# Two weight loads of the opening, issued from ScalarE's DMA queue instead of SyncE's

## The chip, the cores and the metric

The kernel runs on all 8 cores of one Trainium2 chip. Each core has its own run of the same program on its own graphs, and the cores exchange nothing. The metric is the device time of the slowest core, in microseconds (us), as the median over runs.

## What is computed

A batch of 128 graphs of 128 nodes with 256 features each goes through four layers, each followed by a residual addition and a layer norm. Each core takes 16 graphs. Only the first layer matters for the change: an attention over 8 heads whose queries, keys and values come from one product of x with the weights `W_qkv`.

```python
qkv = (x @ W_qkv).reshape(B, N, HEADS, 3, DIM_HEAD)
q, k, v = (jnp.transpose(qkv[..., i, :], (0, 2, 1, 3)) for i in range(3))
dots = jnp.einsum('bhid,bhjd->bhij', q, k) * scale
...
attn = jax.nn.softmax(dots, axis=-1) * LA
attn = attn + LG * adj + LD * jnp.exp(-dist)
out = jnp.einsum('bhij,bhjd->bhid', attn, v)
out = jnp.transpose(out, (0, 2, 1, 3)).reshape(B, N, HEADS * DIM_HEAD)
return out @ W_out + b_out
```

In this program `adj` and `dist` are the same input, and the mask is all ones in the data drawn, though the kernel reads it.

## The kernel before

**Products in halves.** x and the weights are float32. For the projections each is scaled by its largest magnitude and split into two float16 halves (`hi` and `lo`), and a projection is three passes of TensorE per slab (`split_product`, L88). So before a projection can start, the operand has to be measured: VectorE takes the largest magnitude per partition (`magnitude_x` L493, `magnitude_w` L577), TensorE turns that column into rows (`Spread.turn`, L140), VectorE takes the largest of all (`Spread.take`, L148) and works out the scale and its inverse. Then ScalarE writes the `hi` half (`copy_x_hi` L391, `copy_w_hi` L439) and VectorE the `lo` half (`copy_x_lo` L539, `copy_w_lo` L600). V's weights are measured by ScalarE instead, by a sum of magnitudes (`sum_v`, L444).

**The order of the opening** is written out by hand, one list for each engine, and each engine works through its list in order:

- VectorE (`vector_start`): magnitudes of x's first block, its scale, magnitudes of Q, `lo` of x, scale of Q, magnitudes of K, `lo` of Q's first half, scale of K, three more `lo` pieces, then x's second block.
- TensorE (`tensor_start`): turns for x, Q and K with products on the identity between them (`warm_up`, L748), and only then the first projection (`QA`), then `QB`, the turned mask, `KA`, `KB`, the turn for V and the first scores. The first projection stands behind the turn of K's magnitudes, so it waits for K to be measured.
- ScalarE (`scalar_start`): `hi` of x, four pieces of `hi` of Q and K, the copy of the first projection, `sum_v`, the exponential of the first adjacency block (`exp_of_adj`, L414), and on.
- GpSimd: constants and identity, mask tables, the first gate, and x plus bias (`add_bias`, L318), which waits for the output weights, for they share a semaphore with the bias.

**The loads.** All loads go out of SyncE's queue. `Layer0.sync` (from L272) issues, in this order: first block of x (`xt[0]`, 256 KB), weights of Q (512 KB), two small mask loads, weights of K (512 KB), weights of V (512 KB), second block of x (256 KB), mask rows (256 KB, the same 2 KB for every partition), adjacency of two graphs (128 KB), bias, half of x in its other layout (1 MB), the output weights (512 KB) and two more blocks of x. After it come the loads of layers 1, 2 and 3. A partition gets 2 KB of a block of x and 4 KB of the weights of one of Q, K and V. Each load has a semaphore of its own (`xt_loaded`, `w_loaded[Q, K, V]`), and no load waits for a computation at the start. Nothing but the loads is in SyncE's queue there.

Once the opening is over, the slots of all four layers follow one another in each engine's list, and TensorE's list is the long one.

Of the kernel before, what the change touches and what calls it, by code (L numbers as in the profile page):

```python
# [25 lines left out]
G = BATCH // CORES  # L26
# [150 lines left out]
Q, K, V = range(3)  # L177
# [39 lines left out]
class Layer0:  # L217
# [54 lines left out]
    def sync(self, sp):  # L272
        sh, d = self.sh, self.sh.dram
        sp.dma_start(self.xt[:, 0], d["xt"][0]).then_inc(self.xt_loaded[0], 16)
        for i in range(3):
            sp.dma_start(self.w_raw[:, i], d["w_qkv"][:, i]).then_inc(self.w_loaded[i], 16)
            if i == 0:

                for s in range(2):
                    sp.dma_start(self.mask_u8[64 * s:64 * s + G, :], d["nodemask"]).then_inc(self.mask_loaded, 16)  # L280
        sp.dma_start(self.xt[:, 1], d["xt"][1]).then_inc(self.xt_loaded[1], 16)
        sp.dma_start(self.mask_rows_u8[:], d["nodemask"].unsqueeze(0).to_broadcast([N, G, N])).then_inc(self.mask_rows_loaded, 16)
        sp.dma_start(sh.adj[:, 0:2, :], d["adj"][:, 0:2, :]).then_inc(self.adj_loaded[0], 16)
        sp.dma_start(self.b_out[:], d["b_out"].unsqueeze(0).to_broadcast([128, D])).then_inc(self.out_loaded, 16)
        sp.dma_start(sh.x[:, 0:G // 2, :], d["x"][:, 0:G // 2, :]).then_inc(sh.x_loaded[0], 16)
        sp.dma_start(self.w_out[:], d["w_out"]).then_inc(self.out_loaded, 16)
        sp.dma_start(self.xt[:, 2], d["xt"][2]).then_inc(self.xt_loaded[2], 16)
        sp.dma_start(self.xt[:, 3], d["xt"][3]).then_inc(self.xt_loaded[3], 16)
# [152 lines left out]
    def sum_v(self, act):  # L441

        act.wait_ge(self.w_loaded[V], 16)
        self.nc.scalar.activation(self.w_hi[:, V].bitcast(BF16), self.w_raw[:, V], ACT.Abs, accum_out=self.w_most[:, V:V + 1]).then_inc(self.v_summed, 1)  # L444

    def scalar_start(self, act):
        self.copy_x_hi(act, 0)
        for part, columns in WEIGHT_ORDER[:4]:
            self.copy_w_hi(act, part, columns)
        self.copy_piece(act, 0, QA)  # L450
        self.sum_v(act)
        self.exp_of_adj(act, 0)
        self.copy_piece(act, 0, QB)
        self.copy_piece(act, 0, KA)
        self.copy_x_hi(act, 1)
        self.copy_piece(act, 0, KB)
        self.copy_w_hi(act, *WEIGHT_ORDER[4])
        self.exp_scores(act, 0, 0)
        self.copy_piece(act, 1, QA)
        self.exp_scores(act, 0, 1)  # L460
        self.copy_piece(act, 1, KA)
        self.copy_piece(act, 0, V0)
# [1268 lines left out]
```

## Time and profile before

| | |
|---|---|
| time, median of 3 runs | 295.47 us (294.24 to 296.68) |
| profiled execution, span of the slowest core (core 3) | 292.0 us |
| spans of the eight cores | 288.5 to 292.0 us |
| TensorE busy | 261.9 us (90%) |
| VectorE busy | 236.5 us (81%) |
| ScalarE busy | 209.9 us (72%) |
| GpSimd busy | 146.5 us (50%) |
| moved by DMA, core 3 | 20.47 MB |

The span goes from the first to the last instruction of a core in one profiled execution; the time of a run holds a little more, some 3.5 us here between the span and the median. Engines are PE (TensorE matmul), PEld (its weight loads), DVE (VectorE), ACT (ScalarE), POOL (GpSimd) and SP (SyncE); a q behind a name is the engine's sequencer, which issues the transfers. Shares of the DMA engines are a mean over the core's 16 and can go slightly over 1. A transfer's row shows its issue; what lands when is seen by who waits for it and in the times from issue to landing.

### The profile page before, as it was taken

The page shows a single profiled execution, that of the slowest core. Times are in us where ns is not written, and L with a number is a line of the kernel's source. Part 1 is how long each engine was busy: PE and PEld are TensorE (multiplying, and loading weights), DVE is VectorE, ACT ScalarE, POOL GpSimd, SP SyncE. Part 2 cuts the span into 40 slices and gives each one's busy share as a digit, 9 for nine tenths or more (in the row PEclk, how much of TensorE's full clock was granted, in tenths as well). Part 3 has the DMA queues.
Part 4 walks back from the last instruction along what each step waited for, and adds up shares of the span by engine and source line. Part 5 has one row for each costly group of instructions (what it writes and reads, how often), then busy time and mean ns, then how long its engine had stood idle before and what let it go on. Part 6 is the DMA issues. An engine that isn't in the chain of part 4 may idle for free.

```text
span 292.0 us, 6335 instructions; the slowest of 8 cores (288.5 to 292.0 us)
## 1 busy us (share of the span) xinstructions
PE 261.9 (90%) x1924; PEld 192.0 (66%) x1924; DVE 236.5 (81%) x738; ACT 209.9 (72%) x617; POOL 146.5 (50%) x279
## 2 busy tenths in 40 slices
PE   6697999999999999999987999998999999667860
PEld 6584778777787777877765665545666667445640
DVE  2968789697897988888888389996898997989883
ACT  2586877777687677776876347778778886687864
POOL 1160242633527435173385754448366656176874
PEclk9999999999999999999999899999999999999996
DMA  6899997000000000000011413332131121312413
GB/s 178 203 336 207 203 182 298 1 2 1 3 0 2 2 1 2 1 2 0 10 30 36 74 37 72 72 74 51 37 61 36 37 47 37 65 38 47 133 66 117
DMA packets 31170, 20.47 MB, mean 70 GB/s; under 512 B 26144, under 2 KB 27296, under 8 KB 30752
## 3 DMA queue, kind: packets, MB, share of 16 engines
q1 hardware_dynamic: 31136, 20.06, 29.0%
q8 instruction: 16, 0.26, 0.3%
q14 instruction: 18, 0.15, 0.2%
HBM read 11.67 MB, written 2.10 MB: 47 GB/s over the span
## 4 chain that ended last, share of the span: by engine, by line
issue 35%; POOLq 21%; POOL 18%; PE 14%; DMA 5%; DVE 3%; SPq 2%; ACT 2%; ACTq 0%; DVEq 0%
PE bank L88 9%; DMA a_w_out<-in_w_out 5%; POOLq L844 4%; POOL s_x L353 4%; POOLq L350 4%; POOL a_xb L318 3%; POOL a_w_raw L1368 3%; POOL n_y L1400 2%; PE bank L1275 2%; POOLq L352 2%; PE bank L1281 2%; POOLq L332 2%; POOLq L348 2%; POOL n_shift L846 2%; POOLq L336 2%
## 5 line engine op out<-in xcount | busy, mean ns | idle before, releaser
L421 ACT ACTIVATE bank<-bank,a_negmax 128x128 f32<-128x128 f32 x128 | 44.1, 352 | 17.1 <-DVE a_negmax L544 17.0
L556 DVE SCALAR_TENSOR_TENSOR a_prob<-bank,a_weight,a_gate 128x128 f32<-128x128 f32 x128 | 36.0, 344 | 1.1
L331 POOL TENSOR_TENSOR a_gate<-a_exp_adj,s_adj 128x256 f32<-128x256 f32 x8 | 6.6, 825 | 57.3 <-ACT a_exp_adj L414 57.3
L88 PE MATMUL bank<-a_xt_hi,a_w_hi 128*128 128x256 f16 x128 | 35.1, 274 | 0.0
L88 PE MATMUL bank<-a_xt_lo,a_w_hi 128*128 128x256 f16 x128 | 34.9, 273 | 0.0
L88 PE MATMUL bank<-a_xt_hi,a_w_lo 128*128 128x256 f16 x128 | 34.9, 273 | 0.0
L742 PE MATMUL bank<-a_w_out,a_ctx_t 128*128 128x256 f32 x128 | 32.2, 397 | 0.0
L421 ACT ACTIVATION_READ_ACCUMULATOR bank<-bank,a_negmax 128x1 f32 x128 | 27.8, 217 | 0.0
L742 PEld LDWEIGHTS bank<-a_w_out,a_ctx_t 128*128 128x128 f32 x128 | 24.6, 202 | 3.6
L852 ACT ACTIVATE s_x<-n_y,n_shift,n_rstd 128x256 f32<-128x256 f32 x41 | 24.1, 591 | 3.7 <-POOL n_shift L846 3.6
L544 DVE TENSOR_REDUCE a_negmax<-bank 128x4 f32<-128x512 f32 x32 | 20.6, 684 | 6.1 <-PE bank L704 5.7
L715 PE MATMUL bank<-s_ident,a_prob 128*128 128x128 f32 x128 | 19.8, 277 | 3.9 <-DVE a_prob L556 3.9
L840 POOL TENSOR_TENSOR n_rstd<-n_veps,s_minus_half 128x2 f32<-128x2 f32 (+1 forms) x25 | 19.5, 782 | 4.3 <-issue 0.9
L827 DVE BATCH_NORM_STATS2 n_stats<-n_y 128x6 f32<-128x256 f32 x48 | 20.3, 422 | 1.2 <-POOL n_y L1400 0.7
L715 PEld LDWEIGHTS bank<-s_ident,a_prob 128*128 128x128 f32 x128 | 15.2, 142 | 8.0 <-DVE a_prob L556 5.4
L1553 PE MATMUL bank<-a_xt,d_e_att 128*128 128x256 f32 x32 | 11.1, 429 | 10.0 <-DVE a_xt L1478 7.5
L915 DVE TENSOR_TENSOR f_halves<-s_x,f_halves 128x512 f16<-128x512 f32 x24 | 18.5, 771 | 1.2 <-ACT f_halves L908 1.0
L429 ACT COPY a_prob_t<-bank 128x512 f32<-128x512 f32 x32 | 18.6, 584 | 0.7 <-PE bank L715 0.7
L1012 ACT ACTIVATE b_xw<-bank,b_w_scale 128x512 f32<-128x512 f32 x16 | 11.0, 689 | 10.9 <-PE bank L88 10.6
L728 PE MATMUL bank<-a_prob_t,a_v 128*64 128x128 f32 x256 | 17.5, 279 | 0.0
L704 PEld LDWEIGHTS bank<-a_k_t,a_q_t 64*128 64x128 f32 x256 | 17.0, 189 | 0.4
L406 ACT ACTIVATE a_k_t<-bank,a_back 128x512 f32<-128x512 f32 x16 | 11.1, 694 | 8.4 <-PE bank L88 8.3
(199 smaller groups left out, 782.1 us busy)
## 6 DMA issues: line engine op xcount, KB each, us to landing
a_xt<-in_xt SPq DMA_DIRECT2D x8, 256.0 KB, 15.5
s_x<-in_x SPq DMA_DIRECT2D x2, 1024.0 KB, 15.3
result<-s_x SPq DMA_DIRECT2D x7, 256.0 KB, 2.1
a_w_raw<-in_w_qkv SPq DMA_DIRECT2D x3, 512.0 KB, 6.1
s_adj_t<-in_adj_t SPq DMA_DIRECT2D x1, 1024.0 KB, 19.9
s_adj<-in_adj SPq DMA_DIRECT2D x1, 896.0 KB, 16.9
a_w_out<-in_w_out SPq DMA_DIRECT2D x1, 512.0 KB, 13.9
b_w_in<-in_w SPq DMA_DIRECT2D x1, 512.0 KB, 15.6
```

Source lines behind the costliest of these rows:

```text
L88: last = nc.tensor.matmul(dst, left[a][kt], right[b][kt], start=i == 0, stop=i == len(passes) - 1)
L421: last = nc.scalar.activation(block, block, ACT.Exp, bias=self.negmax[s][:, c:c + 1], accum_out=self.rowsum[s][:, c:c + 1])
L429: self.nc.scalar.copy(self.prob_t[s][:].rearrange("p c n -> p (c n)"), self.ps_prob_t[s][:]).then_inc(self.turned_sb, 1)
L544: self.nc.vector.tensor_reduce(self.negmax[s][:], self.ps_score[s][:].rearrange("p (c n) -> p c n", c=HEAD_PAIRS), op=ALU.max, axis=AX.X, ...
L556: last = nc.vector.scalar_tensor_tensor(out=self.prob[s][:, c, :], in0=self.ps_score[s][:, c * N:(c + 1) * N], scalar=self.weight[s][:, c: ...
L715: last = nc.tensor.transpose(self.ps_prob_t[s][:, c * N:(c + 1) * N], self.prob[s][:, c, :], self.sh.ident[:])
L728: last = nc.tensor.matmul(self.ps_ctx[64 * s:64 * s + 64, c * N:(c + 1) * N], self.v[m % 2][:, gg, first:first + DH], self.prob_t[s][:, c, ...
L742: last = nc.tensor.matmul(self.ps_out[:, 0:D], self.ctx_t[:, c, :], self.w_out[:, c, :], start=c == 0, stop=c == HEAD_PAIRS - 1)
L827: return chain.mark(self.nc.vector.bn_stats(self.stats[n % self.DEPTH][:], self.y[n % self.DEPTH][:]))
L840: root = nc.gpsimd.tensor_tensor(self.rstd[:, columns], self.veps[:, columns], self.sh.minus_half[:, 0:count], ALU.pow)
L852: self.nc.scalar.activation(self.sh.x[:, n % G, :], self.y[i][:], ACT.Identity, bias=self.shift[:, i:i + 1], scale=self.rstd[:, i:i + 1]). ...
L915: self.nc.vector.tensor_tensor(self.halves[k % 2][:, :, 1, :], nodes, self.halves[k % 2][:, :, 0, :], ALU.subtract).then_inc(self.lo_done, 1)
```

## The change

The loads of the weights of Q and V leave SyncE's queue. ScalarE's queue issues them, Q first, ahead of everything else in ScalarE's list. SyncE's queue keeps the other loads in their order: first block of x, K, the two mask loads, second block of x and on. The semaphores, their waits and all computation stay as they are.

```diff
     def sync(self, sp):
         sh, d = self.sh, self.sh.dram
         sp.dma_start(self.xt[:, 0], d["xt"][0]).then_inc(self.xt_loaded[0], 16)
-        for i in range(3):
-            sp.dma_start(self.w_raw[:, i], d["w_qkv"][:, i]).then_inc(self.w_loaded[i], 16)
-            if i == 0:
-
-                for s in range(2):
-                    sp.dma_start(self.mask_u8[64 * s:64 * s + G, :], d["nodemask"]).then_inc(self.mask_loaded, 16)
+        sp.dma_start(self.w_raw[:, K], d["w_qkv"][:, K]).then_inc(self.w_loaded[K], 16)
+        for s in range(2):
+            sp.dma_start(self.mask_u8[64 * s:64 * s + G, :], d["nodemask"]).then_inc(self.mask_loaded, 16)
         sp.dma_start(self.xt[:, 1], d["xt"][1]).then_inc(self.xt_loaded[1], 16)
...
+    def load_weights(self, act):
+
+        for i in (Q, V):
+            act.dma_start(self.w_raw[:, i], self.sh.dram["w_qkv"][:, i]).then_inc(self.w_loaded[i], 16)
+
     def scalar_start(self, act):
+        self.load_weights(act)
         self.copy_x_hi(act, 0)
```

## Rows read from the trace of the kernel before

**Rows 1.** The page: TensorE's busy time, and the granted clock in 40 slices.
```profile
PE 261.9 (90%) x1924; PEld 192.0 (66%) x1924; DVE 236.5 (81%) x738; ACT 209.9 (72%) x617; POOL 146.5 (50%) x279
...
PEclk9999999999999999999999899999999999999996
```

**Rows 2.** Window 40 to 80, core 3: PE, PEld, DVE, ACT, POOL busy, clock, DMA share, GB/s.
```profile
40.00:80.00 40.00, 40.00 (x356) 31.39 (x352) 33.13 (x99) 28.94 (x95) 16.80 (x29) 1.00 0.24 76
```

**Rows 3.** Spans of three cores, and their mean granted clock.
```profile
core 0: 291.9 us, clock 0.984
...
core 3: 292.0 us, clock 0.985
core 4: 291.7 us, clock 0.991
```

**Rows 4.** Timeline, core 3, SyncE's queue: start, duration, line, transfer, count.
```profile
0.72 0.40 SPq L274 DMA_DIRECT2D a_xt<-in_xt  x1
1.19 0.42 SPq L276 DMA_DIRECT2D a_w_raw<-in_w_qkv  x1
1.66 0.88 SPq L280 DMA_DIRECT2D a_mask_u<-in_nodemask  x2
2.58 0.89 SPq L276 DMA_DIRECT2D a_w_raw<-in_w_qkv  x2
```

**Rows 5.** Timeline of the opening, core 3; in brackets idle time before and its releaser.
```profile
0.72 1.28 ACT L391 ACT_TABLE_LOAD   x1 [0.72 <-PEq L1725]
...
3.73 0.69 DVE L493 TENSOR_REDUCE a_x_most<-a_xt 128x1 f32<-128x512 f32 x1 [3.73 <-DMA a_xt<-in_xt]
...
5.69 0.72 ACT L391 ACTIVATE a_xt_hi<-a_xt,a_x_inverse 128x512 f16<-128x512 f32 x1 [3.69 <-DVE a_x_inverse L528]
...
6.99 1.22 DVE L577 TENSOR_REDUCE a_w_most<-a_w_raw 128x1 f32<-128x1024 f32 x1 [1.33 <-DMA a_w_raw<-in_w_qkv]
...
9.67 1.21 DVE L577 TENSOR_REDUCE a_w_most<-a_w_raw 128x1 f32<-128x1024 f32 x1
...
11.69 0.27 PE L88 MATMUL bank<-a_xt_hi,a_w_hi 128*128 128x256 f16 x1
...
13.98 1.04 ACT L444 ACTIVATE a_w_hi<-a_w_raw 128x1024 bf16<-128x1024 f32 x1
```

**Rows 6.** Timeline of the opening, core 0, VectorE: magnitudes of x, Q, K.
```profile
3.66 0.69 DVE L493 TENSOR_REDUCE a_x_most<-a_xt 128x1 f32<-128x512 f32 x1 [3.66 <-DMA a_xt<-in_xt]
...
5.51 1.20 DVE L577 TENSOR_REDUCE a_w_most<-a_w_raw 128x1 f32<-128x1024 f32 x1
...
8.95 1.22 DVE L577 TENSOR_REDUCE a_w_most<-a_w_raw 128x1 f32<-128x1024 f32 x1 [0.70 <-DMA a_w_raw<-in_w_qkv]
```

**Rows 7.** Windows of one microsecond, core 3; the columns are those of rows 2.
```profile
1.00:2.00 1.00, 0.31 (x1) 0.31 (x2) 0.00 (x0) 1.00 (x1) 0.61 (x3) 1.00 0.04 10
2.00:3.00 1.00, 1.00 (x6) 1.00 (x6) 0.00 (x0) 0.01 (x1) 0.00 (x0) 1.00 0.67 229
...
4.00:5.00 1.00, 0.73 (x4) 0.54 (x4) 0.43 (x2) 0.00 (x0) 0.00 (x0) 1.00 0.99 111
...
7.00:8.00 1.00, 0.00 (x0) 0.00 (x0) 1.00 (x1) 0.00 (x0) 0.35 (x2) 1.00 0.93 332
```

**Rows 8.** DMA view, core 3, window 0 to 8: packets by size.
```profile
DMA packets 551, 1.54 MB, mean 193 GB/s; under 512 B 111, under 2 KB 111, under 8 KB 551
```

**Rows 9.** Tile view of the weights of Q, K, V, core 3: issue to landing.
```profile
DMA to landing us min/median/max: 5.8/6.1/7.1
```

**Rows 10.** The same view on core 0.
```profile
DMA to landing us min/median/max: 3.9/6.4/7.7
```

**Rows 11.** Timeline, core 4, ScalarE: the exponential of the first adjacency block.
```profile
16.64 0.42 ACT L414 ACTIVATE a_exp_adj<-s_adj 128x256 f32<-128x256 f32 x1 [2.36 <-DMA s_adj<-in_adj]
```

**Rows 12.** Timeline, core 3: x plus bias, and the first use of the output weights.
```profile
20.52 1.26 POOL L318 TENSOR_TENSOR a_xb<-s_x,a_b_out 128x512 f32<-128x512 f32 x1 [1.27 <-DMA a_w_out<-in_w_out]
...
35.97 1.65 PEld L742 LDWEIGHTS bank<-a_w_out,a_ctx_t 128*128 128x128 f32 x8
```

## The prediction

> **What bounds the kernel now.** I read four views. The page comes first: TensorE is busy for 90% of the span at a clock granted in full almost throughout [rows 1]. A window in the middle, 40 to 80 us, has TensorE busy for all of its 40.00 us [rows 2]. So once the opening is over the kernel runs at the pace of a full in-order engine, and what the opening loses or wins is carried to the end about one for one. The second view is the table of cores: the time is that of the slowest, and cores 3, 0 and 4 end within 0.3 us of each other, at 292.0, 291.9 and 291.7 us [rows 3]. So one core that gains doesn't help, and one that loses shows at once. The third is the timeline of the opening. On core 3 VectorE waits until 3.73 us for the first block of x and then, from 5.66 us on, another 1.33 us for Q's weights [rows 5]. It starts K's magnitudes at 9.67 us without a wait, and TensorE starts its first projection at 11.69, which is 2.02 us behind that [rows 5]; its queue has the turn of K's magnitudes ahead of the projection of Q, so it is the magnitudes of K that set it. On core 0 the same chain looks different: Q is there when x is done (5.51 us), and it is K's weights that are waited for, 0.70 us, until 8.95 [rows 6]. The fourth view is the DMA engines by the microsecond: from 2 us on they are about fully used (0.67 in the first full microsecond, then 0.99 and 0.93), though they move between 111 and 332 GB/s [rows 7]. The opening is bound by arrivals, in the order x, Q, K, and the DMA engines that bring them are already full.
>
> **The change, part by part.** It computes nothing new and moves the same bytes. It takes two issues out of SyncE's queue and puts them at the head of ScalarE's.
>
> Issue times. Q is issued at 1.19 us now, K and V, the fifth and sixth transfers of the queue, start at 2.58 us as a pair of 0.89 us [rows 4]. Afterwards Q goes out of ScalarE's queue at about 0.72 us, where that engine now starts its table load [rows 5], which is 0.47 us earlier; V follows at some 1.2 instead of 3.04. K goes out right behind x at 1.19, 1.39 us earlier, and all that stands behind V in SyncE's queue (second block of x, mask rows, adj, bias, x, output weights and on) goes out one issue (0.47 us) earlier for Q and one for V, together about 0.9 us.
>
> ScalarE. Two issues of 0.42 to 0.45 us [rows 4] push its table load of 1.28 us from 0.72 to about 1.6, so it ends near 2.9; its first operation on x starts at 5.69 us [rows 5], once x has been measured, so this costs 0. Without that cover it would be 0.9 us. If instead the table load stays ahead of the issues, Q is issued at 2.0 us, 0.8 us later than now; that bound is used below.
>
> x. The first block of x now has the DMA engines for itself, since it is first in the only queue. Its data flow from about 2.0 us (share 0.04 in the microsecond before [rows 7]) to its landing at 3.73, 1.7 us for 256 KB. In two queues Q runs beside it. No row of before shows two queues of loads at once, so the cost is bounded: from below nothing (x at 3.73), from above x comes with the last byte of Q, 6.99 us on core 3 [rows 5]. I take equal halves of the engines: x needs twice its 1.7 us and lands at 2.0 + 3.4 = 5.4 us. Q doesn't lose by this, as it was behind all of x before; x and Q are done at the same 768 KB either way.
> The row on packets [rows 8] has 551 packets for 1.54 MB, so 440 of them are large, some 3.5 KB each: a block of x reaches the engines in many pieces and can be interleaved with Q. The Trainium skill, page DMA: Bandwidth & Descriptors, section Queues, rings and completion order, says that each DMA engine goes round robin between the queues that hold work, a packet at a time. By that rule x (2 KB per partition) beside Q (4 KB) would end with Q, near 7 us instead of 5.4.
>
> VectorE takes 1.93 us from x's landing to Q's magnitudes (3.73 to 5.66), and 2.68 us from there to K's (6.99 to 9.67) [rows 5]. Core 3: 5.4 + 1.93 = 7.3, against 6.99: 0.3 us late; K's magnitudes at 10.0 against 9.67.
>
> K. It must have landed by then. Now K lands at 8.7 us on core 3 (2.58 + 6.1) and V at 10.1 (3.04 + 7.1) [rows 9]. After the change K and V stand each behind 512 KB or more in their own queue and share the engines, so K ends between its old landing and V's. Two things pull the other way: K is no longer behind the two mask transfers, and a thin stretch of 111 GB/s [rows 7] between the end of Q and K can be filled by the other queue. Core 3 is safe either way (10.1 at worst, 0.4 us). Core 0 isn't: x 2.0 + 2 x 1.66 = 5.3; Q's magnitudes at 5.3 + 1.85 (3.66 to 5.51) = 7.2; K's at 9.9 if K is there. K lands between 8.95 and V's 3.04 + 7.7 = 10.7 [rows 6, 10]; I take 10.2, in the upper half since the engines are full, so the start moves from 8.95 to 10.2, 1.25 us.
>
> V. ScalarE first reads it at 13.98 us [rows 5]; it lands by 10.1 to 10.7 now and no later afterwards: 0.
>
> The rest of SyncE's queue. Where the engines are full, an issue 0.9 us earlier brings no byte earlier, for as many bytes are ahead. On core 4 ScalarE waits 2.36 us for adj, until 16.64 us [rows 11]; adj's 128 KB stand behind the same 2.4 MB as before, so it lands then, and core 4 can be late by up to 2.3 us in its first projection for nothing: it stays at 291.7. The output weights have landed by 20.52 us, when GpSimd starts what it waits for them with, and go into TensorE first at 35.97 us [rows 12]: 0.
> The Trainium skill, same page, section Issuing engines are not separate DMA queues, says that issuing from several engines saves only the sequencer's issue time. The trace agrees as far as it can, since the engines show shares of 0.99 from one queue; by that rule the change is worth at most the 0.47 us of Q's issue and loses nothing.
>
> Clock. It stays at 1.00 (the 2.4 GHz level) in the opening, even in a microsecond in which TensorE does nothing, 7 to 8 us [rows 7]; I take it that another microsecond of idling costs only itself.
>
> Sum: core 3 292.0 + 0.3 = 292.3; core 0 291.9 + 1.25 = 293.15; core 4 291.7. The slowest is then 293.15, which is 1.15 us more than 292.0. The median of the runs, 295.47 us, stands 3.5 us above the profiled span; with the same 3.5 the time is 296.6 us.
>
> **Rivals.**
> A, K overtakes Q. ScalarE's queue gets going late (the table load stays first, Q issued at 2.0), or it gets less than half; K, issued at 1.19, then runs beside Q or ahead of it, and Q lands where K did, 8.7 us. Then K's magnitudes start at 8.7 + 2.68 = 11.4: core 3 1.7 us late, core 0 11.4 - 8.95 = 2.4 us late, ending at 294.3. Time 295.47 + 2.3 = 297.8. The same size comes out if x lands only with Q at 6.99: 6.99 + 1.93 + 2.68 = 11.6 on core 3, 1.9 us, 297.4. For it speaks that a row of Q in one partition is twice as long as one of x (4 against 2 KB); against it that Q and x are issued at the same time, which leaves x at worst where Q lands. This second form is what the round robin that the Trainium skill describes (same page, Queues, rings and completion order) would make of it.
> B, nothing moves. The engines take the transfers in the order of issue, x is hardly touched, and only issue time is saved, which full engines don't turn into bytes: core 3 between 0 and -0.4, core 0 waits for K as before: 295.3 (295.0 to 295.9). This is also the case in which the change doesn't do what it says. For it: Q is first needed 1.9 us behind x and is issued only 0.47 earlier.
> C, faster. x keeps its place (3.73), the second queue fills the thin stretches [rows 7], Q is there by 5.66 on core 3 and K by 8.2 everywhere. Then K's magnitudes start at 5.66 + 2.68 = 8.3 instead of 9.67 on core 3 (gain 1.3), 8.2 instead of 8.95 on core 0 (0.75); core 4 gains nothing, it hangs on adj, unless adj comes earlier too. The slowest then is core 4 at 291.7 or core 0 at 291.15: 0.3 to 0.85 us, time 294.6 to 295.2. It decides for itself from x landing below 5.0 us on core 3 and K below 8.9 on core 0. Against it: a share of 0.99 leaves little to fill.
>
> **How the numbers follow.** Forecast 0.45, A 0.24, B 0.18, C 0.13. The likeliest gives 296.6. The range takes in A's 297.8 with some of the spread between runs (294.24 to 296.68), and B and most of C downwards: 294.7 to 298.2. All cases lie within 2.95 us of 295.47, which is the 1% that a measurement of this kernel can tell from no change: same 0.90. Only A with the spread of runs on top is slower by more, 0.07; faster by more needs something that no row shows, 0.03.
>
> **What would show it.** Right: on core 3 the magnitudes of x start at 5 to 6 us instead of 3.73; Q's at 7 to 8 with no wait for a DMA just before; on core 0 K's start past 9.8; the first projection at about 12.0; two hardware queues with load traffic in the list. A: VectorE waits for Q until past 8 us. B: all starts within 0.3 us of the rows here. C: the first projection below 11 us on core 3. Wrong altogether: a granted clock below 1.00 in the opening, or adj later than 16.6 us on several cores, so that ScalarE waits there.

## The result, and the profile after

Over 20 runs of each the kernel before has a median of 295.13 us and the changed one 296.89 us. The ratio is 1.0057, with a 95% interval of 1.0036 to 1.0078: the change costs 1.7 us (1.1 to 2.3). Some runs of most kernels are in a slower state, in which one die shows a lower granted clock (331.77 us before and 332.80 after are among the 20), and every ratio here leaves them out. The page of the changed kernel, profiled on core 4, the slowest there:

```profile
span 294.3 us, 6335 instructions; the slowest of 8 cores (291.0 to 294.3 us)
...
PE 263.1 (89%) x1924; PEld 192.8 (66%) x1924; DVE 237.6 (81%) x738; ACT 209.6 (71%) x617; POOL 146.1 (50%) x279
...
PEclk9999999999999999999999799999999999999996
...
q1 hardware_dynamic: 30848, 19.02, 26.1%
q10 hardware_dynamic: 288, 1.05, 1.5%
```

Beside the page before [rows 1] the engines do the same work: the counts are equal and the busy times within 1.2 us. New is q10, the second hardware queue, with the 1.05 MB of Q and V: the change does what it says. The timeline of the opening on core 0, the counterpart of [rows 4, 5, 6]:

```profile
0.72 0.39 SPq L274 DMA_DIRECT2D a_xt<-in_xt  x1
0.73 0.89 ACTq L446 DMA_DIRECT2D a_w_raw<-in_w_qkv  x2
1.18 0.42 SPq L275 DMA_DIRECT2D a_w_raw<-in_w_qkv  x1
...
1.66 1.28 ACT L388 ACT_TABLE_LOAD   x1 [1.66 <-PEq L1728]
...
7.68 0.69 DVE L496 TENSOR_REDUCE a_x_most<-a_xt 128x1 f32<-128x512 f32 x1 [7.68 <-DMA a_xt<-in_xt]
...
9.53 1.20 DVE L580 TENSOR_REDUCE a_w_most<-a_w_raw 128x1 f32<-128x1024 f32 x1
...
12.20 1.21 DVE L580 TENSOR_REDUCE a_w_most<-a_w_raw 128x1 f32<-128x1024 f32 x1
...
14.21 0.27 PE L88 MATMUL bank<-a_xt_hi,a_w_hi 128*128 128x256 f16 x1
```

Both queues issue at once, at 0.72 and 0.73 us, and the table load ends at 2.94, far ahead of its first use. But x, which landed at 3.66 us [rows 6], lands at 7.68. Q's magnitudes follow 1.85 us later and K's 2.67 us after those, neither with a wait in brackets: x alone sets the chain on this core. The first projection is at 14.21 us. On core 3 x comes at 7.26 and the first projection at 13.91, against 3.73 and 11.69 [rows 5]:

```profile
7.26 0.69 DVE L496 TENSOR_REDUCE a_x_most<-a_xt 128x1 f32<-128x512 f32 x1 [7.26 <-DMA a_xt<-in_xt]
...
13.91 0.27 PE L88 MATMUL bank<-a_xt_hi,a_w_hi 128*128 128x256 f16 x1
```

Why x is late is in the DMA view of core 4 for 3 to 4 us; the columns of a queue are packets, MB and its share of the 16 engines:

```profile
DMA packets 78, 0.24 MB, mean 240 GB/s; under 512 B 0, under 2 KB 0, under 8 KB 78
...
q10 hardware_dynamic: 39, 0.16, 61.5%
q1 hardware_dynamic: 39, 0.08, 20.9%
```

Each queue moved 39 packets, but Q's carry 4 KB and x's 2 KB. So in this microsecond x doesn't get half of the engines' bytes beside Q, it gets a third; at that share, when x's 256 KB are through, so are Q's 512. On the other seven cores the two counts are within a tenth of each other in the same microsecond, at 37 to 62 packets per queue.

The spans of the cores named in [rows 3]:

```profile
core 0: 293.3 us, clock 0.991
...
core 3: 293.0 us, clock 0.989
core 4: 294.3 us, clock 0.986
```

### The profile page after: what moved, and what is told of

The parts are those of the page before. It is cut to its first block, busy times and chain, and to the rows that moved or that the text cites. A ratio compares the mean times of both kernels' runs of the same rounds, so it can differ in the third digit from the quotient of the medians.

```text
span 294.3 us, 6335 instructions; the slowest of 8 cores (291.0 to 294.3 us)
## 1 busy us (share of the span) xinstructions
PE 263.1 (89%) x1924; PEld 192.8 (66%) x1924; DVE 237.6 (81%) x738; ACT 209.6 (71%) x617; POOL 146.1 (50%) x279
## 3 DMA queue, kind: packets, MB, share of 16 engines
q10 hardware_dynamic: 288, 1.05, 1.5%
## 4 chain that ended last, share of the span: by engine, by line
issue 36%; POOLq 21%; POOL 18%; PE 14%; DVE 6%; DMA 2%; ACT 2%; ACTq 0%; DVEq 0%
PE bank L88 9%; POOLq L847 4%; POOL s_x L350 4%; POOLq L347 4%; POOL a_xb L315 3%; POOL a_w_raw L1371 3%; POOL n_y L1403 2%; PE bank L1278 2%; POOLq L329 2%; POOLq L349 2%; POOLq L333 2%; PE bank L1284 2%; POOLq L345 2%; DMA a_xt<-in_xt 2%; POOL n_shift L849 2%
## 5 line engine op out<-in xcount | busy, mean ns | idle before, releaser
L707 PE MATMUL bank<-a_k_t,a_q_t 64*128 64x128 f32 x256 | 16.9, 272 | 0.0
```

Source lines behind the costliest of these rows:

```text
L707: last = nc.tensor.matmul(self.ps_score[s][:, c * N:(c + 1) * N], self.q_t[m % 2][half(s), c, nodes], self.k_t[m % 2][half(s), c, nodes], ...
```

## The experiments

Eleven kernels were run. Each has one profiled execution, and the time of e2 rests on three runs, those of e5, e6, e9 and e10 on two each. In the table, "x" is the start of x's magnitudes (L493 before), "first" and "second" the mean over the earlier and the later core of each pair of neighbours (0 and 1, 2 and 3, and so on), Q and K the starts of their magnitudes, "projection" the first product with x, all means over the eight cores of the profiled execution, in us. The ratio is to the kernel before, with its 95% interval.

| kernel | x | first | second | Q | K | projection | ratio |
|---|---|---|---|---|---|---|---|
| before | 3.62 | 3.50 | 3.73 | 6.03 | 9.05 | 11.09 | 1 |
| changed | 6.47 | 5.59 | 7.34 | 8.32 | 11.03 | 13.08 | 1.0057 (1.0036 to 1.0078) |
| e1 only Q moved | 6.76 | 5.87 | 7.66 | 8.61 | 11.28 | 13.31 | 1.0052 (1.0027 to 1.0076) |
| e2 only V moved | 5.98 | 5.35 | 6.61 | 8.67 | 11.58 | 13.85 | 1.0073 (1.0039 to 1.0108) |
| e3 one queue, Q before x | 5.88 | 5.45 | 6.30 | 7.72 | 10.38 | 12.43 | 1.0037 (1.0015 to 1.0059) |
| e4 masks moved | 3.74 | 3.58 | 3.90 | 6.97 | 9.66 | 11.77 | 1.0036 (0.9999 to 1.0073) |
| e5 Q in rows of 2 KB | 5.93 | 4.95 | 6.90 | 8.38 | 11.05 | 13.18 | none |
| e6 Q, V wait for x | 3.58 | 3.40 | 3.75 | 12.39 | 15.07 | 17.37 | 1.0232 (1.0130 to 1.0333) |
| e7 only x moved | 6.06 | 5.57 | 6.55 | 7.91 | 10.57 | 12.60 | 1.0035 (1.0011 to 1.0058) |
| e8 masks late | 3.61 | 3.41 | 3.81 | 6.57 | 9.25 | 11.40 | 0.9987 (0.9953 to 1.0021) |
| e9 K waits for x | 6.87 | 5.94 | 7.80 | 8.72 | 11.50 | 13.53 | 1.0092 (1.0059 to 1.0125) |
| e10 K, V wait for x | 6.21 | 5.85 | 6.58 | 8.06 | 12.09 | 14.20 | 1.0181 (1.0146 to 1.0217) |
| e11 masks late, adj early | 3.64 | 3.50 | 3.79 | 6.64 | 9.32 | 11.53 | 1.0031 (0.9998 to 1.0064) |

**e1: Q alone in ScalarE's queue** (against the changed kernel).

```diff
         sp.dma_start(self.w_raw[:, K], d["w_qkv"][:, K]).then_inc(self.w_loaded[K], 16)
         for s in range(2):
             sp.dma_start(self.mask_u8[64 * s:64 * s + G, :], d["nodemask"]).then_inc(self.mask_loaded, 16)
+        sp.dma_start(self.w_raw[:, V], d["w_qkv"][:, V]).then_inc(self.w_loaded[V], 16)
...
-        for i in (Q, V):
+        for i in (Q,):
             act.dma_start(self.w_raw[:, i], self.sh.dram["w_qkv"][:, i]).then_inc(self.w_loaded[i], 16)
```

> Only Q goes to ScalarE's queue; V stays in SyncE's queue behind K. Theory T (Q's bytes beside x's make x late, and all follows x): x's magnitudes start at 5.2 to 7.7 us over the cores as in the changed kernel (3.5 to 3.8 before), Q's 1.85 us behind, first projection 12.1 to 14.2, time 1.3 to 2.1 us above the kernel before. Rival R1 (it is V beside K that makes K late, and K the first projection): K now has its queue's full share once Q is in, so the loss is at most half, under 0.9 us. Rival R2 (any load in a second queue costs, whatever its size): the same as T here.

Measured: x at 5.62 to 8.08 us, the loss 0.52%, 1.5 us. With V back in its old queue nothing gets better, so V beside K (R1) isn't what costs.

**e2: V alone in ScalarE's queue** (against the kernel before, its loop written out; so are e3, e7, e4, e8 and e11).

```diff
         sp.dma_start(self.w_raw[:, Q], d["w_qkv"][:, Q]).then_inc(self.w_loaded[Q], 16)
         for s in range(2):
             sp.dma_start(self.mask_u8[64 * s:64 * s + G, :], d["nodemask"]).then_inc(self.mask_loaded, 16)
         sp.dma_start(self.w_raw[:, K], d["w_qkv"][:, K]).then_inc(self.w_loaded[K], 16)
-        sp.dma_start(self.w_raw[:, V], d["w_qkv"][:, V]).then_inc(self.w_loaded[V], 16)
...
     def scalar_start(self, act):
+        act.dma_start(self.w_raw[:, V], self.sh.dram["w_qkv"][:, V]).then_inc(self.w_loaded[V], 16)
```

> Only V goes to ScalarE's queue, Q stays behind x in SyncE's. T: V's 512 KB run beside x, so x's magnitudes start at 5.2 to 7.7 us; Q is behind x and lands late too, 7.5 to 9, so VectorE waits for Q as well; first projection at 12.5 to 14.5, time 1.5 to 2.5 us above the kernel before, though Q's own place is unchanged. R1: V beside K only: x at 3.6, K late by up to 1.7 us, time up to 1.2 above. A rival by which only Q's move harms: no loss, within 0.4 us.

Measured: the loss is 0.73%, 2.2 us. V is first read past 14 us, and still its place costs. Core 5, magnitudes of Q:

```profile
8.71 1.22 DVE L576 TENSOR_REDUCE a_w_most<-a_w_raw 128x1 f32<-128x1024 f32 x1 [1.45 <-DMA a_w_raw<-in_w_qkv]
```

x came at 5.33 us there, and then Q was waited for by another 1.45 us: it stands behind x in its own queue, and V's bytes went past both. A load that nobody needs early is as harmful beside x as one that is needed next. The first projection comes even later than in e1, at a mean of 13.85 against 13.31 us, since Q isn't through when x is; in time the two intervals overlap.

**e3: one queue, Q ahead of x.**

```diff
-        sp.dma_start(self.xt[:, 0], d["xt"][0]).then_inc(self.xt_loaded[0], 16)
         sp.dma_start(self.w_raw[:, Q], d["w_qkv"][:, Q]).then_inc(self.w_loaded[Q], 16)
+        sp.dma_start(self.xt[:, 0], d["xt"][0]).then_inc(self.xt_loaded[0], 16)
         for s in range(2):
             sp.dma_start(self.mask_u8[64 * s:64 * s + G, :], d["nodemask"]).then_inc(self.mask_loaded, 16)
```

> One queue only, as before, but Q is issued ahead of x. T (what matters is how many bytes the engines move before x's last): x has 768 KB up to its end, so its magnitudes start at 5.0 to 6.5 us, Q's 1.85 us behind without a wait, first projection 11.8 to 13.0, time 0.8 to 1.8 us above the kernel before. R2 (two queues at once cost more than the bytes): x lands distinctly earlier than in the changed kernel, mean under 5.5 us against 6.5 there, and the loss is under 1.0 us.

Measured: 0.37%, 1.1 us, with x at 5.25 to 6.46 us, mean 5.88. The two lines of core 0 are the changed kernel's picture again, x late and Q there without a wait, from one queue:

```profile
6.46 0.69 DVE L492 TENSOR_REDUCE a_x_most<-a_xt 128x1 f32<-128x512 f32 x1 [6.46 <-DMA a_xt<-in_xt]
8.30 1.20 DVE L576 TENSOR_REDUCE a_w_most<-a_w_raw 128x1 f32<-128x1024 f32 x1
```

So most of the delay is the 512 KB ahead of x's last byte: 2.26 us of x's 2.85. The rest, 0.6 us in x's mean, lies with the later core of each pair (7.34 against 6.30 us); the earlier ones are level (5.59 against 5.45). The intervals of the two ratios overlap, so in time it isn't settled.

**e7: x alone in ScalarE's queue.**

```diff
-        sp.dma_start(self.xt[:, 0], d["xt"][0]).then_inc(self.xt_loaded[0], 16)
         sp.dma_start(self.w_raw[:, Q], d["w_qkv"][:, Q]).then_inc(self.w_loaded[Q], 16)
...
     def scalar_start(self, act):
+        act.dma_start(self.xt[:, 0], self.sh.dram["xt"][0]).then_inc(self.xt_loaded[0], 16)
```

> Only x's first block goes to ScalarE's queue; SyncE's has Q, masks, K, V in their order before. T2: nothing depends on which of the two queues holds which; x in 2 KB rows beside Q in 4 KB rows lands with Q as in the changed kernel, its magnitudes start at a mean of 6.0 to 6.9 us, Q's 1.85 us behind without a wait, 1.2 to 2.0 us above the kernel before. Rival (ScalarE's queue is slower or starts later than SyncE's, so what is in it lands late): x's mean above 7.3 us. Rival (it has precedence): x under 5 us and no loss.

Measured: x at a mean of 6.06 us and a loss of 0.35%, 1.0 us, a little under what was expected. x has no precedence in either queue, and which queue holds which moves its mean by 0.4 us, most of it on the later cores (6.55 against 7.34). On core 3, from 3 to 4 us, the queues stand at 39 packets with 0.16 MB (Q, now q1) and 34 with 0.07 MB (x, now q10):

```profile
q1 hardware_dynamic: 39, 0.16, 73.0%
q10 hardware_dynamic: 34, 0.07, 19.7%
```

**e5: Q in rows as short as x's.**

```diff
-        for i in (Q, V):
-            act.dma_start(self.w_raw[:, i], self.sh.dram["w_qkv"][:, i]).then_inc(self.w_loaded[i], 16)
+        for kt in range(KT):
+            act.dma_start(self.w_raw[:, Q, kt], self.sh.dram["w_qkv"][:, Q, kt]).then_inc(self.w_loaded[Q], 16)
+        act.dma_start(self.w_raw[:, V], self.sh.dram["w_qkv"][:, V]).then_inc(self.w_loaded[V], 16)
...
     def magnitude_w(self, dve, i):
-        dve.wait_ge(self.w_loaded[i], 16)
+        dve.wait_ge(self.w_loaded[i], 32 if i == Q else 16)
```

> The changed kernel, but ScalarE's queue loads Q as two loads of 256 KB with rows of 2 KB, as long as x's, then V. Theory T2 (the engines alternate between the two queues packet by packet, so x, in 2 KB rows, waits for twice its own bytes of Q in 4 KB rows): now x waits only for as many bytes as its own, 512 KB instead of 768 in all, and its magnitudes start at a mean of 4.3 to 5.3 us over the cores, against 6.5 in the changed kernel. The second half of Q then alternates with K's rows of 4 KB and gets a third of the bytes, so Q lands at 8 to 9 us and VectorE waits for it by 1 to 3 us: no gain in time, 1.3 to 2.5 us above the kernel before. Rival (x's delay is that of having a second queue in use, or a fair share by bytes): x stays at a mean of 6 to 7 us.

Measured: the DMA view of core 3 from 2 to 3 us shows equal packets that now carry equal bytes:

```profile
q1 hardware_dynamic: 49, 0.10, 35.6%
q10 hardware_dynamic: 48, 0.10, 33.9%
```

x, though, did what was expected on four cores only, 4.80 to 5.12 us; on the other four it came at 6.81 to 7.00, and its mean of 5.93 misses the 4.3 to 5.3 given. The row length sets the shares where both queues are busy, but it isn't all that sets x's landing. Its time is 296.42 us in both runs, without an interval; Q was waited for on five of the eight cores, so no gain was to be had.

**e9 and e10: what splits the cores in two groups.** Both start from the changed kernel; e9 has the first part of the diff, e10 both.

```diff
         sp.dma_start(self.xt[:, 0], d["xt"][0]).then_inc(self.xt_loaded[0], 16)
+        sp.wait_ge(self.xt_loaded[0], 16)
         sp.dma_start(self.w_raw[:, K], d["w_qkv"][:, K]).then_inc(self.w_loaded[K], 16)
...
         for i in (Q, V):
+            if i == V:
+                act.wait_ge(self.xt_loaded[0], 16)
```

> The changed kernel, but SyncE's queue waits for x's first block to land before it issues K and all behind it; ScalarE's queue has Q and V from the start. Open is why x's magnitudes start in two groups of cores in the changed kernel, at 5.2 to 5.9 and at 6.9 to 7.7 us. T3 (alternation with Q brings x to 5.2 to 5.9; the late group is x's last packets standing behind a thin stretch of the engines that is there anyway near 5 us, before the change too): the two groups stay, mean 6 to 7. Rival (what is issued behind x in SyncE's queue holds its last packets up): one group, all eight cores at 5.9 us or earlier. Under both, K is issued at 6 to 7 us, lands past 11 and is waited for, so the time is 2 us or more above the kernel before.

> As the run before, but V too is issued only when x has landed, so up to then x and Q alone are in flight, 768 KB in two queues. T3: both groups again, latest cores near 7 us, as the thin stretch doesn't come from the transfers behind. Rival (it takes more outstanding transfers than these two to hold x up): all cores at 5.9 us or earlier. K and V land late, the time is 2 us or more above the kernel before.

Measured: both groups stay, in e9 at 5.8 to 6.1 and 7.2 to 8.2 us, in e10 at 5.5 to 5.9 and 6.7 to 6.9. So what stands behind x and Q doesn't make the groups. It isn't without effect: from e9 to e10, where V is held back as well, the later cores come 1.2 us earlier in the mean (7.80 to 6.58), and on core 0 of e9, from 7 to 8 us, the last packets of x trickle in on q1 while V streams past them:

```profile
q10 hardware_dynamic: 71, 0.25, 64.9%
q1 hardware_dynamic: 4, 0.01, 1.6%
```

At the end of x the two queues are thus no longer level. But e7 has V behind Q too, and its later cores are at 6.55, so how much V adds stays open. Of e9's expectation one part failed: K, issued only when x had landed, was waited for on one core alone, by 0.86 us.

The table shows what goes with the groups: in the changed kernel the late cores are 0, 3, 4 and 6, one of each pair of neighbours, and the same holds for x in e1, e2, e3, e5, e7 and e9 and for Q's magnitudes in the kernel before (cores 1, 3, 5 and 6). It doesn't hold for x in e10, where cores 0 and 1 are both late (6.91 and 6.85 us) and 4 and 5 both early (5.57 and 5.85). What the engines move does split by pairs there: from 3 to 4 us cores 0, 2, 5 and 6 show 197 to 250 GB/s and their neighbours 326 to 393. Which of the two is late changes from kernel to kernel. The gap between them is 0.23 us where x is alone in front, 0.85 in e3 and 1.75 in the changed kernel, both with 768 KB up to x's end, and 0.72 in e10, where nothing stands behind these. The Trainium skill, page HBM Reference, section Specifications (TRN2), says that the two cores of a domain share its bandwidth; the traces fit this, with one of two neighbours served faster instead of both equally, but no run here loaded on one core of a pair alone, so that it is the memory is argued and not shown.

A landing is also the last of its packets, not the mean. The DMA view of core 1 in e10, from 4 to 5, 5 to 6 and 6 to 7 us, and the start of x's magnitudes there:

```profile
DMA packets 70, 0.14 MB, mean 139 GB/s; under 512 B 22, under 2 KB 22, under 8 KB 70
...
DMA packets 10, 0.00 MB, mean 4 GB/s; under 512 B 8, under 2 KB 8, under 8 KB 10
...
DMA packets 3, 0.00 MB, mean 2 GB/s; under 512 B 2, under 2 KB 2, under 8 KB 3
```
```profile
6.85 0.69 DVE L499 TENSOR_REDUCE a_x_most<-a_xt 128x1 f32<-128x512 f32 x1 [6.85 <-DMA a_xt<-in_xt]
```

Nearly all of the bytes of x and Q are in by 5 us, and x's magnitudes start at 6.85, as the last of some dozen stragglers, most of them under 512 bytes, come in. The thin stretch near 5 us, seen before the change as 111 GB/s [rows 7], is there on some cores of most kernels of this study, and nothing here explains it.

**e6: ScalarE's loads wait for x.**

```diff
+        act.wait_ge(self.xt_loaded[0], 16)
         for i in (Q, V):
             act.dma_start(self.w_raw[:, i], self.sh.dram["w_qkv"][:, i]).then_inc(self.w_loaded[i], 16)
```

> The changed kernel, but ScalarE waits for x's first block to land before it issues Q and V. T: x has the engines for itself and K only, which is behind it: its magnitudes start at 3.4 to 3.8 us as before the change. Q, issued at about 3.7 us, then has half of the packets beside K's and what follows and lands at 8 to 9.5 us; VectorE waits for it by 2.5 to 4 us, first projection 12.7 to 14.2 us, 1.5 to 2.5 us above the kernel before. So a late x is not needed for the loss if Q is late. Rival (the loss of the change is x alone, and Q beside K is harmless): Q lands by 7 us and the loss is under 0.7 us.

Measured: x is back at 3.33 to 3.86 us, but the loss is 2.3%, 6.8 us, far past the 1.5 to 2.5 expected. Core 0, ScalarE's issue and the magnitudes of Q:

```profile
3.75 0.95 ACTq L447 DMA_DIRECT2D a_w_raw<-in_w_qkv  x2
...
13.16 1.22 DVE L581 TENSOR_REDUCE a_w_most<-a_w_raw 128x1 f32<-128x1024 f32 x1 [7.48 <-DMA a_w_raw<-in_w_qkv]
```

Q takes 9.4 us from issue. The DMA view of this core says where: in 5 to 7 us only q1 has packets, and q10 shows its first 28 in 7 to 9 us.

```profile
q1 hardware_dynamic: 315, 0.52, 77.8%
...
q1 hardware_dynamic: 141, 0.19, 55.0%
q10 hardware_dynamic: 28, 0.11, 14.9%
```

A queue that joins late, beside one with much already issued, doesn't get every other packet at once; cores 1, 5 and 7 show its first packets in 6 to 7 us, the others later, and why is open. The step that failed in the expectation is thus Q's landing: it was put at 8 to 9.5 us, and Q's magnitudes start at 11.6 to 13.2. They start 6.4 us later in the mean than before the change (12.39 against 6.03), which is about the whole loss.

Something else happens in that wait. The windows of core 4, of two microseconds (TensorE first, the granted clock third from last):

```profile
8.00:10.00 2.00, 0.00 (x0) 0.00 (x0) 0.00 (x0) 0.00 (x0) 0.41 (x2) 1.00 0.92 251
10.00:12.00 2.00, 0.00 (x0) 0.00 (x0) 0.00 (x0) 0.00 (x0) 0.00 (x0) 0.56 0.82 132
12.00:14.00 2.00, 0.00 (x0) 0.00 (x0) 0.83 (x1) 0.00 (x0) 0.00 (x0) 0.50 0.63 183
...
20.00:22.00 2.00, 2.00 (x17) 1.58 (x15) 1.19 (x2) 1.15 (x2) 0.00 (x0) 0.88 1.03 338
22.00:24.00 2.00, 2.00 (x20) 1.75 (x19) 0.41 (x3) 1.72 (x5) 0.90 (x2) 1.00 1.02 344
```

TensorE had nothing to do from 7 to 14 us; the granted clock fell from 1.00, the 2.4 GHz level, to 0.50, the 1.2 GHz level, and stayed there until about 20 us, with TensorE at work again from 14 us on. It fell so on seven of the eight cores. On core 3 TensorE stood idle just as long, from 7.1 to 14.4 us, and the clock stayed at 1.00:

```profile
10.00:12.00 2.00, 0.00 (x0) 0.00 (x0) 0.00 (x0) 0.00 (x0) 0.00 (x0) 1.00 1.04 311
12.00:14.00 2.00, 0.00 (x0) 0.00 (x0) 0.82 (x1) 0.00 (x0) 0.00 (x0) 1.00 1.06 376
```

The first scores start at 24.91 us on that core, and on cores 0 and 4, which take up work at the same 14.4 us and had the clock fall, at 24.81 and 26.13. By this comparison the clock cost between nothing and 1.2 us up to there; the loss is Q's lateness. In the changed kernel TensorE stood idle too, from 4.2 to 8.4 us on core 0, and the clock stayed at 1.00.

**e4: the masks in ScalarE's queue; e8: the masks behind V.** Both are attempts at a kernel better than either. The diff is e8's; e4 has the two mask loads at the head of `scalar_start`, on `act`, instead of behind V.

```diff
         sp.dma_start(self.w_raw[:, Q], d["w_qkv"][:, Q]).then_inc(self.w_loaded[Q], 16)
-        for s in range(2):
-            sp.dma_start(self.mask_u8[64 * s:64 * s + G, :], d["nodemask"]).then_inc(self.mask_loaded, 16)
         sp.dma_start(self.w_raw[:, K], d["w_qkv"][:, K]).then_inc(self.w_loaded[K], 16)
         sp.dma_start(self.w_raw[:, V], d["w_qkv"][:, V]).then_inc(self.w_loaded[V], 16)
+        for s in range(2):
+            sp.dma_start(self.mask_u8[64 * s:64 * s + G, :], d["nodemask"]).then_inc(self.mask_loaded, 16)
```

> Only the two mask loads (2 KB each) go to ScalarE's queue; SyncE's has x, Q, K, V in this order without them. T: 4 KB beside x cost it nothing, x's magnitudes stay at 3.5 to 3.8 us; K is no longer behind the mask loads and lands 0.3 to 0.7 us earlier, so cores that waited for it (0.7 to 1.0 us on three of eight) gain and the others keep their times: 0 to 0.6 us faster than the kernel before. R2: a second queue in use costs by itself: x at 4.5 us or later and a loss of 0.7 us or more.

> The kernel before with one queue, the two mask loads moved behind V. They are first needed on GpSimd for the mask that TensorE turns at about 14.5 us. T: x as before, 3.4 to 3.8 us; K lands where the masks left it, 0.2 to 0.7 us earlier, so cores that waited for K by 0.7 to 1.0 us gain half of it: 0 to 0.6 us faster than the kernel before. Rival (the stretch of the opening in which the engines move nearly nothing, 4.5 to 5.5 us, is not the masks' doing): Q and K land no earlier, or later as with the masks on ScalarE's queue, where Q landed at 6.0 to 7.7; time within 0.4 us or up to 1 us above.

Measured: x stays early in both (3.4 to 4.2 us in e4, 3.3 to 3.9 in e8). e4 was expected to gain and didn't: 1.0036, the interval down to 0.9999; Q lands later, on core 3 at 7.69 us against 6.99 [rows 5]:

```profile
7.69 1.22 DVE L576 TENSOR_REDUCE a_w_most<-a_w_raw 128x1 f32<-128x1024 f32 x1 [1.79 <-DMA a_w_raw<-in_w_qkv]
```

e8 was expected to gain as well and can't be told from the kernel before, and there too Q's mean is later, 6.57 against 6.03, and K's no earlier (9.25 against 9.05). Both, and e11, issue K at 1.64 to 1.66 us, right behind Q, instead of 2.58, and Q comes 0.5 to 0.9 us later in all three. A load issued close behind seems to take something from the one in front even in the same queue; the spread between cores is of that size, so this stays a remark.

**e11: the first adjacency block ahead of the mask rows**, with e8's order.

```diff
-        sp.dma_start(self.mask_rows_u8[:], d["nodemask"].unsqueeze(0).to_broadcast([N, G, N])).then_inc(self.mask_rows_loaded, 16)
         sp.dma_start(sh.adj[:, 0:2, :], d["adj"][:, 0:2, :]).then_inc(self.adj_loaded[0], 16)
+        sp.dma_start(self.mask_rows_u8[:], d["nodemask"].unsqueeze(0).to_broadcast([N, G, N])).then_inc(self.mask_rows_loaded, 16)
```

> One queue as before; the two mask loads move behind V, and the first adjacency block goes ahead of the mask rows. In the kernel before ScalarE waits for that block on one core by 2.4 us, and in two of the runs above on others by 1.5 to 2.8. T: x at 3.3 to 3.9 us as before, no core waits for the adjacency block, the mask rows are in time for GpSimd at about 16.4 us; the slowest core gains 0.3 to 1.0 us: ratio 0.996 to 0.999. Rival (cores that wait there have a clock or an arrival elsewhere that hides it, or the mask rows become what is late): no difference, within 0.2%.

Measured: no core waits for the adjacency block, but the gain expected, a ratio of 0.996 to 0.999, isn't there: 1.0031 (0.9998 to 1.0064). No kernel tried is shown to beat the one before; e8 can't be told from it.

## Why the prediction was right, and where it wasn't

The forecast was 296.6 us, a loss of 1.15 us, no change by the measure of 1%; measured were 296.89 and 1.7 us. The direction holds, and so does the first half of the mechanism: x shares the engines with Q, and its lateness is carried through. How late x comes and what sets the slowest core were wrong, and that the time came out close is in part luck. Of the signs that the forecast named, Q without a wait, K on core 0 past 9.8 us and the two queues came; on core 3 x at 5 to 6 us, Q at 7 to 8 and the first projection at about 12.0 didn't: they were at 7.26, 9.11 and 13.91.

**x's landing (mis-sized).** The step took equal halves of the engines, x at 5.4 us. Measured is a mean of 6.47, and 7.26 on core 3. The failed part is the equal halves: where both queues are busy packets alternate about one for one, x's are half as long, and it gets a third (the DMA rows of the changed kernel and e7); half is true for e5's row length. A second slip hid the first. The 1.7 us that were doubled are not all flow: from 2 to 3 us the engines moved 229 GB/s [rows 7], at which x's 0.26 MB are through near 3.1 us (an estimate), and x's magnitudes start at 3.73. A third of the engines, worked with the forecast's own 1.7 us, would give 2.0 + 5.1 = 7.1 us; the four early cores come at 5.16 to 5.85, as early as e3's at 5.25 to 5.66, which have the same 768 KB in one queue. So for these cores 5.4 was hit by two errors that cancel. The four late ones, 6.86 to 7.68, are late besides by something that no step of the forecast had, and that goes with their place in a pair. The round robin of the Trainium skill (DMA: Bandwidth & Descriptors, Queues, rings and completion order) was weighed and put x near 7 us; the counts of 39 and 39 packets agree with it, and for core 3 that was the better value.

**The chain behind x (right).** 1.93 us to Q's magnitudes, 2.68 to K's and 2.02 to the first projection were taken; core 3 shows 1.85, 2.66 and 2.14, without a wait. That Q isn't waited for on any core is as said.

**K on core 0 (wrong).** The step had K land at 10.2 us there and set the end, 1.25 us late. K's magnitudes start at 12.20 without a wait: x set them. Only core 5 waited for K, by 0.29 us:

```profile
10.05 1.22 DVE L580 TENSOR_REDUCE a_w_most<-a_w_raw 128x1 f32<-128x1024 f32 x1 [0.29 <-DMA a_w_raw<-in_w_qkv]
```

On core 0 K's price of 1.25 us stood in for a part of x's that was too small: by x the chain there is 3.25 us late in K's magnitudes (12.20 against 8.95), and still the span came to 293.3 us, beside the 293.15 of the sum. That is luck.

**Core 4 (right at first, then not).** It was to lose nothing, being held by the adjacency block until 16.64 us [rows 11]. Its first projection is 2.5 us later, at 13.38 against 10.86, and the block's exponential runs at 16.71, without a wait:

```profile
16.71 0.40 ACT L411 ACTIVATE a_exp_adj<-s_adj 128x256 f32<-128x256 f32 x1
```

The first scores start at 20.34 us against 20.18, so the late x was swallowed up to there. Still its span grew from 291.7 to 294.3. The window of 160 to 170 us, core 4, before and then after, shows the granted clock at 1.00 and 0.83:

```profile
160.00:170.00 10.00, 9.14 (x57) 6.22 (x56) 6.00 (x18) 4.97 (x9) 6.55 (x10) 1.00 0.29 55
```
```profile
160.00:170.00 10.00, 8.59 (x46) 5.52 (x47) 5.20 (x16) 4.81 (x11) 5.83 (x11) 0.83 0.32 54
```

On core 0 it is the other way round, 0.84 before and 1.00 after, and a first projection 3.2 us later costs its span 1.4. By the mean clocks of the two profiles (0.991 to 0.986 on core 4, 0.984 to 0.991 on core 0) such dips cost core 4 some 1.5 of its 2.6 us and gave core 0 some 2.0 back, an estimate; the rest of core 4's is open. So which core is last in one profile isn't settled by the opening alone, and the sum by single cores was finer than a profile can carry. Over the eight cores of the two profiled executions the mean span grew by 2.0 us, as did the mean start of the first projection (11.09 to 13.08). Over more runs it is less: the mean span is 291.3 us in the 23 runs of the kernel before that stand beside e1 and count for its ratio, and 292.8 in 18 of the changed one, 1.5 us more. The one for one passage, assumed from a full TensorE [rows 2], is thus near the truth and may be a little high.

**Q's and V's issue, table load, clock of the opening (right).** Q and V were issued at 0.73 us in 0.89, the table load moved to 1.66, nothing waited for it or for V, and the clock stayed at 1.00. What stands behind K in SyncE's queue did not go out 0.9 us earlier, though: on core 3 the two small mask issues took 1.58 us instead of 0.88, and the second block of x was issued at 3.27 us against 3.52. This cost nothing that the rows show.

**The rivals.** B, nothing moves, falls: x was not left alone. C needed x below 5.0 us on core 3. A's second form, x with Q's last byte at 11.6 for K on core 3, is what core 3 shows: 11.77. Its loss of 1.9 us is nearer to the measured 1.7 than the forecast's 1.15, though both lie in its interval. A's first form, Q behind K, didn't occur. No run tests its price of 2.3 us; e6, which issues Q later still, at 3.3 to 3.9 us, lost 6.8, as Q's magnitudes start at 11.6 us at the earliest. The rule that a second issuing engine only saves issue time (the Trainium skill, page DMA: Bandwidth & Descriptors, section Issuing engines are not separate DMA queues) fits in that no kernel here gained anything; it doesn't bound what can be lost.

## What to carry to other kernels

What one queue gives for nothing is order: the first thing needed is ahead of all the rest. Put a second queue beside it at the start, and what it holds takes its share from the most urgent load, however little hurry it is in itself, and the larger share if its rows are longer (4 against 2 KB here); so ask of a moved load not when it arrives but what it runs beside. Where the engines were already full, a saved issue of 0.4 us bought nothing.

## What the runs showed that was not expected

- Two hardware queues that are both busy alternate about one for one by packets of 2 and 4 KB: 39 and 39 packets for 0.16 and 0.08 MB, 49 and 48 for 0.10 and 0.10 MB. It isn't so at the start (50 and 12 on core 0 of the changed kernel from 2 to 3 us) nor at the end (4 and 71 in e9). And a queue that joined 3 us later had its first packets more than 3 us after its issue (core 0 of e6: issued 3.75, first seen in 7 to 9 us).
- Of two neighbouring cores one mostly gets its first loads later: x by 0.2 us with 256 KB up to its end, by 0.7 to 1.9 us with 768 KB up to it. In e10 both cores of one pair were late.
- On core 4 of e6 the granted clock fell to 0.50 in the middle of an idle stretch of TensorE of 7 us, and TensorE worked from 14 to 20 us at that level before it was back at 1.00. On core 3 of the same run an idle stretch as long passed with the clock at 1.00, and on core 0 of the changed kernel an idle stretch of 4.2 us passed with the clock at 1.00.
- A load's landing can be 1 to 2 us behind nearly all of its bytes (e10, core 1).
